# MLP stage of a fused patch-embedding and transformer kernel: packed columns, nested branch products, items of three hidden tiles

## What was changed

Four things change in the MLP stage, and the attention stage stays as it is.

- Packing: the image rows of a pair lie at partitions 0 to 71 (three DMAs for a tensor in place of one), and the products work on 328 columns (`TOK`) in place of 384.
- Nesting: `fc1` of an S pair forms the product of the first 64 channels, then adds channels 64 to 95 in the same PSUM bank, then channels 96 to 191; Gelu reads the bank after each of the three levels. Per hidden tile this is 2, 1 and 3 matmuls. The low parts are stacked along the contraction rows, for which GpSimd builds a fourth block of `xs`, and there are 12 transposes in place of 9.
- Items: `fc1`, Gelu, split and `fc2` go by items of three hidden tiles and one level (2 items for L, 6 for S), with two buffers of Gelu results and four of `gH` and `gL`; `fc2` of an S item follows `fc1` two items later. `fc1` of an item's tile waits for Gelu of the same tile of the item before, since each tile has one bank.
- Engines: of three tiles, ScalarE now casts two to `gH` and VectorE one; VectorE forms two `gL` and GpSimd one. The low parts of the normalised rows move from VectorE to GpSimd, statistics are taken two pairs ahead, and `mT` has two buffers. The set-up gains a load of 1.18 MB (three blocks of 128 x 768 fp32) and prepares the nested weights.

```diff
@@ -41,6 +41,9 @@
 SCALE = HD ** -0.5
 LOW_ROW = 32
 NHT = HID // P
+TOK = 2 * SEQ
+GRP = 3
+MID = KEEP[1] - KEEP[2]
...
         gT = sb("gT", [P, NHT, C * P])
...
+        parts = [flat[:, i * GRP * TOK // 2:(i + 1) * GRP * TOK // 2].bitcast(F16)
+                 .rearrange("p (t n) -> p t n", t=GRP) for i in range(8)]
+        gH, gL = parts[0:4], parts[4:8]
+        gF = [gT[:, GRP * i:GRP * (i + 1), 0:TOK] for i in range(2)]
@@ -291,12 +301,26 @@
             return at(m, per, c) if k == "L" else at(m, 3 * per, c - 2 * per * LARGE)
...
+        def items(k):
+            return {"L": 2, "S": 6}[k]
+        def level(k, i):
+            return 0 if k == "L" else 2 - i % GRP
+        def group(k, i):
+            return i if k == "L" else i // GRP
+        def slot_of(m, i):
             off = m if isinstance(m, int) else m[1]
...
+            return (2 * off + i) % 4
+        def first_items(m, k, i, n):
+            return isinstance(m, int) and k == "L" and 2 * m + i < n
         @block.sync
@@ -483,13 +512,30 @@
             run_steps(pool, step)
...
+            def mpower(m, u):
+                pool.wait_ge(m_vs, at(m, 1, 1))
+                nc.gpsimd.tensor_tensor(m_rs[u][:, :], m_ve[u][:, :], neghalf[:, 0:C], ALU.pow).then_inc(m_rstd, 1)
+            def mlows(m, k):
+                pool.wait_ge(m_hi, at(m, 1, 1))
+                if k == "L":
+                    nc.gpsimd.tensor_tensor(xs[:, :, D:2 * P], xn[:, :, P:D], xs[:, :, P:D],
+                                            ALU.subtract).then_inc(m_lf, 1)
+                    nc.gpsimd.tensor_tensor(xs[:, :, 2 * P:3 * P], xn[:, :, 0:P], xs[:, :, 0:P],
+                                            ALU.subtract).then_inc(m_lo, 1)
+                else:
+                    nc.gpsimd.tensor_tensor(xs[:, :, 2 * P:3 * P], xn[:, :, BLK:D], xs[:, :, P:2 * P],
+                                            ALU.subtract)
+                    nc.gpsimd.tensor_tensor(xs[:, :, 0:BLK], xn[:, :, 0:BLK], xs[:, :, BLK:P], ALU.subtract)
+                    nc.gpsimd.tensor_copy(xs[:, :, 3 * P:3 * P + 4 * MID]
+                                          .rearrange("p c (r n) -> p c r n", r=4)[:, :, 0:4:2, :],
+                                          xs[:, :, P:P + MID].unsqueeze(2).to_broadcast([P, C, 2, MID]))                        .then_inc(m_lf, 1)
+                    nc.gpsimd.tensor_tensor(xs[:, :, 3 * P + MID:3 * P + 2 * MID], xn[:, :, BLK:BLK + MID],
+                                            xs[:, :, P:P + MID], ALU.subtract).then_inc(m_lo, 1)
             def mres(m, u, k):
                 for s in (s_mx2, s_mh1):
...
+                    pool.wait_ge(s[u], at_parity(m, 48))
...
+            def gelu_low(m, k, i):
+                b = slot_of(m, i)
+                pool.wait_ge(m_ha, mlp_at(m, k, 4, 2 * i + 2))
+                nc.gpsimd.tensor_tensor(gL[b][:, 1, :], gF[i % 2][:, 1, :], gH[b][:, 1, :],
+                                        ALU.subtract).then_inc(m_lp, 1)
...
             def mstep(m, u, ko, kb, kf, k2):
...
+                if k2:
+                    mpower(plus(m, 2), u)
+                if kf:
+                    mlows(plus(m, 1), kf)
+                if kb:
+                    for i in range(items(kb)):
+                        gelu_low(m, kb, i)
+                if kf:
+                    mres(plus(m, 1), 1 - u, kf)
+            mpower(0, 0)
@@ -696,32 +746,46 @@
             act.wait_ge(s_zero, 1)
             run_steps(act, step)
...
+            def mhigh(m, k):
                 act.wait_ge(m_xn, at(m, C, C))
                 if later(m, 1):
                     act.wait_ge(m_tpe, at(plus(m, -1), 2, 2))
...
+                o = 0 if k == "L" else BLK
+                nc.scalar.activation(xs[:, :, o:o + D], xn[:, :, :], ACT.Copy).then_inc(m_hi, 1)
+            def gelus(m, k, i):
+                row = 0 if k == "L" else 1 + level(k, i)
+                for j in range(GRP):
+                    t = GRP * group(k, i) + j
+                    act.wait_ge(m_f1, mlp_at(m, k, NHT, GRP * i + j + 1))
+                    if not first_items(m, k, i, 2):
+                        if j == 1:
+                            act.wait_ge(m_lp, mlp_at(m, k, 2, i - 1))
+                        else:
+                            act.wait_ge(m_ld, mlp_at(m, k, 4, 2 * (i - 2) + 1 + j // 2))
+                    nc.scalar.activation(gF[i % 2][:, j, :], bank[j][:, 0:TOK], ACT.Gelu,
                                          bias=b_fc1[:, row, t:t + 1], scale=1.0 / WS).then_inc(m_g, 1)
+            def gelu_high(m, k, i):
+                b = slot_of(m, i)
+                if not first_items(m, k, i, 4):
+                    act.wait_ge(m_f2, mlp_at(m, k, 2 * C, C * (i - 3)))
+                for j in range(2):
+                    act.wait_ge(m_g, mlp_at(m, k, NHT, GRP * i + j + 1))
+                    nc.scalar.activation(gH[b][:, j, :], gF[i % 2][:, j, :], ACT.Copy).then_inc(m_ha, 1)
             def mstep(m, u, ko, kb, kf, k2):
...
+                if kb:
+                    for i in range(items(kb)):
+                        gelus(m, kb, i)
@@ -814,13 +878,24 @@
             dve.wait_ge(s_bmm, 4)
             link(V.tensor_tensor(b_fc1[:, :, :], G0[:, 0:4 * NHT].rearrange("p (a t) -> p a t", a=4),
...
+                                 columns[:, 2 * len(NORMS):2 * len(NORMS) + NHT].unsqueeze(1).to_broadcast([P, 4, NHT]), ALU.add))
             raw0, raw1 = [t.rearrange("p a n -> p (a n)")[:, 0:HID] for t in (gT[:, NHT // 2:NHT, :], scr)]
...
+            for t, r in enumerate((raw0, raw1)):
+                link(V.tensor_scalar(r, raw_fc1[:, t, :], bcol[:, 6, t:t + 1], WS, ALU.mult, ALU.mult))
+            split(w_fc1["L"], raw0, raw1)
+            w = w_fc1["S"]
+            for t in range(3):
+                link(V.tensor_scalar(raw_fc1s[:, t, :], raw_fc1s[:, t, :], gain_s[:, t:t + 1], WS,
+                                     ALU.mult, ALU.mult))
+            free(V.memset(w[0:BLK, 1, :], 0.0))
+            free(V.tensor_copy(w[:, 0, :], raw_fc1s[:, 0, :]))
+            free(V.tensor_copy(w[:, 2, :], raw_fc1s[:, 1, :]))
+            link(V.tensor_copy(w[:, 3, :], raw_fc1s[:, 2, :]))
+            free(V.tensor_tensor(w[BLK:P, 1, :], raw_fc1s[BLK:P, 0, :], w[BLK:P, 0, :], ALU.subtract))
+            free(V.tensor_tensor(w[2 * MID:3 * MID, 2, :], raw_fc1s[2 * MID:3 * MID, 1, :],
+                                 w[2 * MID:3 * MID, 2, :], ALU.subtract))
+            link(V.tensor_tensor(w[:, 4, :], raw_fc1s[:, 2, :], w[:, 3, :], ALU.subtract))
             for i in range(2):
...
             def mnorm(m, u):
                 dve.wait_ge(m_rstd, at(m, 1, 1))
                 if later(m, 1):
...
+                    dve.wait_ge(m_lo, at(plus(m, -1), 1, 1))
                 for c in range(C):
...
+            def mT_copy(m, u, k):
+                nb = 3 if k == "L" else 4
+                dve.wait_ge(m_tpe, at(m, 2, 1))
+                V.tensor_copy(mT[u][:, 0:nb, 0:2 * P].rearrange("p t (c n) -> p c t n", c=2),
+                              half(TP[0])[:, 0:2 * nb * P].rearrange("p (c t n) -> p c t n", c=2, t=nb))\
+                    .then_inc(m_t, 1)
+                dve.wait_ge(m_tpe, at(m, 2, 2))
+                V.tensor_copy(mT[u][:, 0:nb, 2 * P:TOK],
+                              half(TP[1])[:, 0:nb * 2 * IMG].rearrange("p (t n) -> p t n", t=nb)).then_inc(m_t, 1)
...
+            def gelu_split(m, k, i):
+                b = slot_of(m, i)
+                if not first_items(m, k, i, 4):
+                    dve.wait_ge(m_f2, mlp_at(m, k, 2 * C, C * (i - 3)))
+                dve.wait_ge(m_ha, mlp_at(m, k, 4, 2 * i + 1))
+                V.tensor_tensor(gL[b][:, 0, :], gF[i % 2][:, 0, :], gH[b][:, 0, :], ALU.subtract).then_inc(m_ld, 1)
+                dve.wait_ge(m_g, mlp_at(m, k, NHT, GRP * i + 3))
+                V.tensor_copy(gH[b][:, 2, :], gF[i % 2][:, 2, :]).then_inc(m_hd, 1)
+                dve.wait_ge(m_hd, mlp_at(m, k, 2, i + 1))
+                V.tensor_tensor(gL[b][:, 2, :], gF[i % 2][:, 2, :], gH[b][:, 2, :], ALU.subtract).then_inc(m_ld, 1)
             yacc = (bank[3], G0, G1)
             def mstep(m, u, ko, kb, kf, k2):
                 if kf:
...
                     mnorm(plus(m, 1), 1 - u)
...
+                if k2:
+                    mstats(plus(m, 2), u)
+                if kb:
+                    gelu_split(m, kb, 0)
+                if kf:
+                    mT_copy(plus(m, 1), 1 - u, kf)
+                if kb:
+                    gelu_split(m, kb, 1)
                 if ko:
                     madds(plus(m, -1), 1 - u, ko)
                 if kb == "S":
...
+                    for i in range(2, items(kb)):
+                        gelu_split(m, kb, i)
             mstats(0, 0)
             mnorm(0, 0)
@@ -1414,75 +1490,81 @@
             yacc = (bank[3], G0, G1)
...
+            def mT_transposes(m, k):
+                nb = 3 if k == "L" else 4
+                pe.wait_ge(m_lo, at(m, 1, 1))
```

(91 more changed lines are left out.)

160 lines of the change are left out of this document (46 added, 114 removed).

## The program it belongs to

```python
H = 12; ALPHA = (1, 2, 3); B, N, C = x.shape; B2 = B // 2

def _mlp_branch(xp, w1, b1, w2, b2, keep_ch):
    cmask = (jnp.arange(C) < keep_ch).astype(xp.dtype)
    h = jax.nn.gelu(xp * cmask @ w1 + b1, approximate=False)      # w1: 192 x 768
    return (h @ w2 + b2) * cmask                                  # w2: 768 x 192

nl2 = _ln(x[:B2], n2l_g, n2l_b)
ns2 = _ln(x[B2:], n2s_g, n2s_b)
m_large = _mlp_branch(nl2, w_fc1, b_fc1, w_fc2, b_fc2, C)
m_small = sum(gumbel_weights[i] * _mlp_branch(ns2, w_fc1, b_fc1, w_fc2, b_fc2, C // ALPHA[i])
              for i in range(3))
return x + jnp.concatenate([m_large, m_small], axis=0)
```

## Baseline

| what | value |
|---|---|
| time, three runs | 2582.9, 2588.79, 2603.05 us, median 2588.79 us |
| profiled execution, span | 2600.7 us |
| TensorE (PE) busy | 2275.3 us, 87% |
| VectorE (DVE) busy | 1893.5 us, 73% |
| ScalarE (ACT) busy | 1379.9 us, 53% |
| GpSimd (POOL) busy | 795.9 us, 31% |
| MLP, first matmul of the L part | at 2049.8 us |
| MLP, first and last matmul of the first products of the S part | at 2233.5 and 2591.3 us |
| granted TensorE clock from 2100 to 2590 us | 1.00 |

### Profiler output for the unedited kernel

One profiled execution on the slowest core, in us unless ns is written; L12 is line 12 of the kernel. 1 busy time (PEld: TensorE's weight loads), 2 busy tenths in 40 slices (PEclk: granted clock), 3 DMA queues, 4 the chain that ended last, 5 costly groups with the idle time before them and its releaser, 6 DMA issues.

```text
span 2600.7 us, 71026 instructions
## 1 busy us (share of the span) xinstructions
PE 2275.3 (87%) x27392; PEld 1531.4 (59%) x27392; DVE 1893.5 (73%) x4276; ACT 1379.9 (53%) x2530; POOL 795.9 (31%) x791
## 2 busy tenths in 40 slices
PE   5488888888888889899999999999998688988988
PEld 3255555555555555566566656656665466766666
DVE  5767777777777777766676666666675599888887
ACT  0366656666666665655655555555554333444444
POOL 1222222222222222222222222222221355555554
PEclk9889889999898888899998899899998699999999
DMA  1000000000000000000000000000000122111110
GB/s 68 10 18 21 18 18 18 18 18 18 18 18 18 18 18 18 19 20 27 20 18 27 18 19 29 20 18 27 18 18 15 55 69 74 57 40 38 36 39 17
DMA packets 50286, 69.93 MB, mean 27 GB/s; under 512 B 5136, under 2 KB 29200, under 8 KB 50192
## 3 DMA queue, kind: packets, MB, share of 16 engines
q1 hardware_dynamic: 50192, 68.62, 8.1%
HBM read 41.66 MB, written 26.94 MB: 26 GB/s over the span
## 4 chain that ended last, share of the span: by engine, by line
PE 59%; issue 14%; ACT 9%; DVE 9%; POOL 8%; DMA 0%; ACTq 0%; POOLq 0%; DVEq 0%; SPq 0%
PE bank L1257 15%; PE bank L1147 14%; PE bank L1166 7%; PE bank L1295 5%; POOL probs L510 4%; PE bank L1313 4%; PE bank L1169 4%; ACT probs L626 3%; PE bank L1326 3%; PE bank L1145 3%; DVE negmax L950 2%; DVE hvar L894 2%; POOL resb L498 2%; ACT sq L580 1%; POOL rstd L488 1%
## 5 line engine op out<-in xcount | busy, mean ns | idle before, releaser
L950 DVE TENSOR_REDUCE negmax<-bank 128x3 f32<-128x492 f32 (+1 forms) x768 | 480.3, 665 | 281.3 <-PE bank L1257 272.8
L626 ACT ACTIVATE probs<-bank 128x492 f32<-128x492 f32 (+1 forms) x768 | 411.0, 591 | 59.4 <-PE bank L1257 57.1
L1257 PE MATMUL bank<-kT,qT 64*128 64x164 f16 (+3 forms) x3072 | 279.7, 248 | 115.3 <-DVE negmax L950 79.5
L1257 PE MATMUL bank<-qT,kT 64*128 64x164 f16 (+3 forms) x3072 | 305.7, 242 | 63.3 <-ACT probs L626 48.5
L712 ACT ACTIVATE gT<-bank,b_fc 128x384 f32<-128x384 f32 x384 | 200.5, 578 | 240.6 <-PE bank L1440 229.0
L1257 PEld LDWEIGHTS bank<-kT,qT 64*128 64x128 f16 (+3 forms) x3072 | 143.7, 100 | 266.4 <-DVE negmax L950 140.3
L1257 PEld LDWEIGHTS bank<-qT,kT 64*128 64x128 f16 (+3 forms) x3072 | 156.3, 99 | 209.7 <-ACT probs L626 150.2
L510 POOL TENSOR_TENSOR probs<-gT,probs 128x384 f16<-128x384 f32 x192 | 180.0, 937 | 230.3 <-DVE probs L1075 229.7
L1461 PE MATMUL bank<-w_fc,probs 128*128 128x192 f16 (+2 forms) x3456 | 220.1, 223 | 16.3 <-POOL probs L510 16.3
L460 POOL TENSOR_TENSOR os_<-on,os_ 128x192 f16<-128x192 f32 x64 | 35.1, 548 | 649.9 <-ACT os_ L646 649.9
L1461 PEld LDWEIGHTS bank<-w_fc,probs 128*128 128x128 f16 x3456 | 207.8, 98 | 31.1 <-DVE outb L1064 17.4
(11 more groups left out here) (202 smaller groups left out, 4383.5 us busy)
## 6 DMA issues: line engine op xcount, KB each, us to landing
h_scratch<-outb SPq DMA_DIRECT2D x32, 288.0 KB, 2.1
hin<-h_scratch SPq DMA_DIRECT2D x32, 288.0 KB, 2.8
x_scratch<-outb SPq DMA_DIRECT2D x32, 288.0 KB, 2.1
x2in<-x_scratch SPq DMA_DIRECT2D x32, 288.0 KB, 2.9
h1in<-h_scratch SPq DMA_DIRECT2D x32, 288.0 KB, 3.1
hin<-in_txt SPq DMA_DIRECT2D x32, 192.0 KB, 2.5
out<-outb SPq DMA_DIRECT2D x32, 192.0 KB
patches<-in_patches SPq DMA_DIRECT2D x32, 100.0 KB, 2.2
```

Of the source, the lines that this page charges most:

```text
L626: nc.scalar.activation(probs[0:rows, c, heads_of(g), :], SE[t % 2][0:rows, 0:HG * SEQ].rearrange("p (h s) -> p h s", h=HG), ACT.Exp).then_ ...
L950: V.tensor_reduce(out=negmax[0:rows, c, heads_of(g)], in_=SM[t % 2][0:rows, 0:HG * SEQ].rearrange("p (h s) -> p h s", h=HG), op=ALU.max, a ...
L1257: last = mm(bank_of[t % 2][q:q + m, cols], lhs[r:r + BLK, h // 2, o:o + m], rhs[r:r + BLK, h // 2, SEQ * b:SEQ * (b + 1)], start=True, sto ...
```

## Expected

Three engines near 14.5 us, linked by small items, were to bound an S pair at 17 us; 2589 - 86 (S pairs) - 21 (L pairs) + 5 (set-up) = 2487 us, range 2455 to 2525 us.

## On the chip

Run time went up by 4.6%.

The changed kernel takes 2711.71 us in the median of five runs (2703.19 to 2733.05), against 2588.79 us before: 1.0458 times the time before, 95% interval 1.039 to 1.0525. It is slower by 123 us, where 2487 us were forecast.

What follows compares the result with a forecast made beforehand.

Steps and rivals of the forecast that it cites:

- the work of each engine: S pair of the MLP stage: TensorE about 14.5 us, VectorE 14.4 us, ScalarE 14.5 us with the row cast.
- the hand-offs: S pair: chain fc1, Gelu, cast, subtraction, fc2 links the engines by small items, so 17 us instead of near 14.5.
- VectorE's term: S pair: casts 2.1 us, subtractions 8.4 us, low parts of the rows gone; 14.4 us, from 19.7 before.
- ScalarE's twelve casts: S pair: 12 new casts on ScalarE, at the price of a Gelu of 328 columns, add 6 us.
- the prediction's own price of a Gelu: S pair on ScalarE: 18 Gelus took 9.2 us before, so 8 us after the change.
- VectorE's six casts: S pair: VectorE's casts fall from 7.2 us to a third and fewer columns, 2.1 us.
- The gain of an L pair: L pair from 11.5 to 10.2 us: TensorE 9.9 less 0.7 us, VectorE 10.4 to about 8; 21 us less in all.
- The rival that was named: Items do not overlap, fc1 waiting for Gelu: 4.7 us an item, 28 us per S pair, about 2690 us; slower 0.03.

## Review

### Why the prediction was wrong

**The main cause.** The change takes the statistics two pairs ahead and puts them at the front of each step on VectorE, and their power at the front on GpSimd. They read x2, whose load can be issued only after the residual of two pairs earlier, and that residual runs at the end of GpSimd's step. So the front of two in-order queues waits in every pair (VectorE about 3 us for the load), behind it the low parts of the next pair's rows, behind these the transposes, which the change puts in the middle of TensorE's step, and behind these everything. TensorE stands still for about 4 us in an L pair and 10 us in an S pair, and then runs at a granted clock of 0.50 (1.2 GHz) for a while: the 27 matmuls after a stop took 4.52 us, and 27 like them before it took 2.39. With the statistics and their power alone moved behind the second item of the step, and nothing else, the kernel took 2591 us in place of 2712, and the pairs fell from 15.4 to 11.2 us and from 25.9 to 22.2 us. That is the whole loss of 123 us against the kernel before.

**The rest of the miss.** Against the forecast the kernel is 225 us too long: 16 x (25.9 - 17.0) in S and 16 x (15.4 - 10.2) in L. Of this, 16 x (4.2 + 3.7) = 126 us went when the statistics and their power were moved. Another 16 x (22.2 - 17.2) = 80 us went when, in the S part, the rest of the next pair's row work and the adds of the last pair were moved as well. The remaining 16 us in L and 3 us in S came back in no run.

**The step that failed.** The prediction added up the work of each engine (14.5, 14.4 and 14.5 us for an S pair on TensorE, VectorE and ScalarE), allowed 2.5 us for the hand-offs and got 17 us; for an L pair 10.2 us in the same way. It looked for hand-offs only among the items (first product, Gelu, cast, subtraction, second product). It did not follow the next pair's rows through the new order: which load the statistics wait for, when that load is issued, and which work stands behind them. So it put this wait at nothing, where the runs showed 10 us of standstill in an S pair (25.9 us long in place of 17) and 4 us in an L pair (15.4 in place of 10.2). The order could be read ahead of the result: the diff has the statistics ahead of the first split and the power ahead of the low parts, and in the kernel the load of x2 waits for the residual of two pairs earlier.

**What was right.** The prices of the work were close. With the statistics, the transposes, the row cast, the low parts, the adds and the residual of an S step moved to other places in their queues, and every instruction and size of the change kept, an S pair took 17.2 us, and the kernel 2497 us (0.9598 of the time before, 0.9499 to 0.9698), about the 2487 us of the forecast. That the total came so near is in part luck: the L pair still took 11.2 us in that run, and by pairs the kernel comes to 2589 - 16 x 5.2 - 16 x 0.3 + 5 = 2506 us. In the four stretches of that run from 2250 to 2450 us TensorE was busy 14.9 us of a pair, ScalarE 12.9 and VectorE 16.4, where 14.5, 14.5 and 14.4 had been reckoned: VectorE's term was 2 us too small, and it is the one that bounds that kernel (busy 96% of these stretches). ScalarE's twelve casts were put at 6 us, but at the prediction's own price of a Gelu (8 us for 18) they come to 5.3, and 5.1 were measured. VectorE's six casts took 682 ns each in the mean, where 0.35 us had been reckoned and 329 ns were measured in the changed kernel: they run beside GpSimd instructions there, and a cast beside the residual took 1.53 us. The price of an instruction on VectorE was thus not fixed, but grew as the engines came to work side by side. The set-up cost 5 us, as forecast.

**The gain of an L pair.** It was put at 1.3 us (11.5 to 10.2). With the statistics moved it was 11.2 us, and no run brought it lower: in that run TensorE still waits 1.5 us a pair for the low parts at the transposes. VectorE was busy 9.7 us of that pair, where about 8 had been reckoned; three normalising instructions beside the residual took 3.3 us of it. What the L pair takes with its rows out of the way as well was not tried.

**The rival that was named.** For a slower kernel the prediction had the items not overlapping at all, 2690 us. The time came out near it by luck, not by that mechanism: TensorE had no idle time ahead of its first products, and in one S step with the statistics moved six items in a row started 2.2 us apart in the mean, 13 us for six, where the rival had 4.7 us for one. In the changed kernel the items between two stops have the same pace. The time is lost between the pairs.

**More than one thing stood in the wrong place.** Moving the transposes of the next S pair later as well, on top of the statistics, gained nothing (2583 us; an S pair took 22.6 us in place of 22.2): TensorE then waited 3.6 us a pair for the adds of the pair before and 2.5 us for Gelu behind the row cast. Putting the row cast and the low parts behind the second item and the adds ahead of the statistics, on top of both, brought 2549 us (19.8 us for an S pair), and taking GpSimd's residual away from beside the normalisation as well brought 2497 us (17.2 us). Whether the last two need the later transposes was not tried. With the statistics left in front but reading a copy of x2 loaded earlier, the kernel took 2637 us: the late load is more than half of the loss, and the place of the statistics at most the rest. In that run the copy was still 1.9 us late in the L part, so the two shares are not exact.

### What to carry to other kernels

When a change takes work out of busy engines and also reorders a software pipeline, sum the engines' work for the lower bound, but then walk the look-ahead work through each in-order queue: what does the first instruction of the step wait for, when is its load issued, and what stands behind it. Work for two steps ahead belongs behind the work of this step, or its buffer must be freed earlier. In this case a profile in which no engine was more than 75% busy, and one group held nearly all of TensorE's idle time, was the sign that work stood in the wrong place; moving one piece took back the loss, and the gain needed several more moves.

### What the runs showed of the hardware

The normalising instruction (128x192 fp32, `tensor_scalar`) took 370 ns in the median of the kernel before and 1450 ns in the changed one (min/median/max, first and last start):

```profile
L1041 DVE TENSOR_SCALAR xn<-x2in,mv,rstd x96: 365/370/1036, 2043.6 to 2557.6; 128x192 f32<-128x192 f32 x96
```

```profile
L1126 DVE TENSOR_SCALAR xn<-x2in,m_mv,m_rs x96: 366/1450/1570, 2056.7 to 2690.2; 128x192 f32<-128x192 f32 x96
```

In the changed kernel GpSimd's two residual adds of 1.4 to 1.65 us run beside it; with the residual moved in the S part the median was 374 ns, and a cast and a subtraction that then ran beside the residual took 1.53 and 1.62 us, where 0.32 and 0.50 us are usual. The difference of 1080 ns fits a wait for most of one GpSimd instruction. The Trainium skill, page "SBUF — State Buffer", section "Who interferes with whom", says that a `tensor_scalar` can enter modes in which it also takes the port pair that VectorE shares with GpSimd, and that the one that issues first holds this pair for its whole instruction while the other fully blocks; the trace agrees, by 370 against 1450 ns beside adds of 1.4 us, though no run here shows the mode itself.

TensorE's clock followed the stops: the granted clock was 0.73 in an S stretch with stops of 10 us in each pair, and 0.93 to 1.00 in four stretches of the run without them, whose longest waits of TensorE were near 2 us. The 27 matmuls behind a stop took 4.52 us in place of 2.39, at a granted clock of 0.50 in place of 1.00, so that this stop cost its length and about 2 us more. The Trainium skill, page "TensorE: Matmul & The Clock Gate", section "HAM oscillation — how this bites in real kernels", describes a kernel whose matmuls start at the lower clock again after each wait for data; the trace agrees, by 4.52 against 2.39 us for 27 matmuls.
